# Graph, attention and expert layer in fp32: early V projection reordered, column-paired key-value products, mixture loop reordered

**Profile.** One profiled execution on the slowest core, in us unless ns is written; L12 is line 12 of the kernel. 1 busy time (PEld: TensorE's weight loads), 2 busy tenths in 40 slices (PEclk: granted clock), 3 DMA queues, 4 the chain that ended last, 5 costly groups with the idle time before them and its releaser, 6 DMA issues.

```text
span 1189.5 us, 15052 instructions
## 1 busy us (share of the span) xinstructions
PE 1128.4 (95%) x5547; PEld 972.2 (82%) x5547; DVE 371.7 (31%) x987; ACT 250.2 (21%) x388; POOL 293.9 (25%) x236
## 2 busy tenths in 40 slices
PE   5999999999999999999999887988999999999998
PEld 4886888878899988888777665876699999998887
DVE  5844355656631011322211111343342211111111
ACT  4421111112233343211101001323312111112000
POOL 5002111121132255300043322333304323225000
PEclk9998999999999999999999999999899999999999
DMA  6213011122243565503289766666203212225321
GB/s 232 85 45 103 6 28 55 60 66 66 61 131 110 194 240 204 180 13 129 64 239 278 207 192 195 175 180 183 77 20 110 64 58 58 57 58 186 106 98 71
DMA packets 144516, 139.28 MB, mean 117 GB/s; under 512 B 6635, under 2 KB 120635, under 8 KB 144188
## 3 DMA queue, kind: packets, MB, share of 16 engines
q1 hardware_dynamic: 143148, 135.51, 37.0%
q10 hardware_dynamic: 1296, 2.79, 0.6%
HBM read 102.32 MB, written 35.96 MB: 116 GB/s over the span
## 4 chain that ended last, share of the span: by engine, by line
PE 70%; issue 15%; POOL 7%; DMA 3%; ACT 2%; DVE 2%; SPq 1%; DVEq 0%; POOLq 0%; ACTq 0%
PE ps L1521 9%; PE ps L1522 9%; PE ps L1523 9%; PE ps L1785 6%; PE ps L1786 6%; PE ps L1787 6%; POOL cL L765 5%; PE ps L1832 3%; PE ps L1833 3%; PE ps L1831 3%; DMA woR<-in 3%; PE ps L1531 2%; PE ps L1595 2%; PE ps L1644 2%; PE ps L1646 2%
## 5 line engine op out<-in xcount | busy, mean ns | idle before, releaser
L1521 PE MATMUL ps<-w_hi,xnH 128*128 128x512 f32 x480 | 191.3, 399 | 0.0
L1523 PE MATMUL ps<-w_hi,xnL 128*128 128x512 f32 x480 | 187.6, 391 | 0.0
L1522 PE MATMUL ps<-w_lo,xnH 128*128 128x512 f32 x480 | 187.6, 391 | 0.0
L1523 PEld LDWEIGHTS ps<-w_hi,xnL 128*128 128x128 f32 x480 | 90.5, 189 | 19.3
L1521 PEld LDWEIGHTS ps<-w_hi,xnH 128*128 128x128 f32 x480 | 90.7, 189 | 18.0
L1522 PEld LDWEIGHTS ps<-w_lo,xnH 128*128 128x128 f32 x480 | 90.7, 189 | 17.7
L765 POOL TENSOR_TENSOR cL<-cR,cH 128x1280 fp32r<-128x1280 f32 x20 | 58.4, 2923 | 155.2 <-ACT cH L981 155.2
L715 POOL TENSOR_TENSOR acc<-acc,cw 128x320 f32<-128x320 f32 x40 | 35.4, 884 | 172.7 <-ACT cw L887 171.9
L1644 PE MATMUL ps<-xnH,w_hi 128*128 128x416 f32 (+1 forms) x192 | 70.5, 367 | 2.8 <-DVE mL L1292 2.7
L1646 PE MATMUL ps<-xnH,w_lo 128*128 128x416 f32 (+1 forms) x192 | 69.2, 360 | 0.0
L1645 PE MATMUL ps<-xnL,w_hi 128*128 128x416 f32 (+1 forms) x192 | 69.1, 360 | 0.0
(11 more groups left out here) (312 smaller groups left out, 2072.2 us busy)
## 6 DMA issues: line engine op xcount, KB each, us to landing
cR<-c_d SPq DMA_DIRECT2D x20, 640.0 KB, 5.3
foldin<-in SPq DMA_DIRECT2D x32, 256.0 KB, 2.7
guR<-in SPq DMA_DIRECT2D x16, 512.0 KB, 5.5
c_d<-cw SPq DMA_DIRECT2D x40, 160.0 KB
w_raw<-in SPq DMA_DIRECT2D x12, 512.0 KB, 6.6
xb<-in SPq DMA_DIRECT2D x10, 512.0 KB, 4.5
qs0H<-qT_d SPq DMA_DIRECT2D x10, 512.0 KB, 7.0
qs0L<-qT_d SPq DMA_DIRECT2D x10, 512.0 KB, 7.9
```

Source lines behind the costliest of these rows:

```text
L1521: pe.matmul(target, xnH[:, kc, cols], wH[w][:, kc, :], start=(kc == 0), stop=False)
L1522: pe.matmul(target, xnH[:, kc, cols], wL[w][:, kc, :], start=False, stop=False)
L1523: mm = pe.matmul(target, xnL[:, kc, cols], wH[w][:, kc, :], start=False, stop=(kc == KC - 1))
```

**Old kernel.**

| what | value |
|---|---|
| median of 3 runs | 1190.69 us (1190.27 to 1196.07) |
| profiled execution, its own time | 1191.53 us |
| its span | 1189.5 us, granted TensorE clock 0.982 |
| PE busy | 1128.4 us, 95% |
| DVE, ACT, POOL busy | 371.7, 250.2, 293.9 us |
| PE waits in L1722 (first matmul of `aggregate`), called issue | 18.1 us, 9 times |
| PE waits in L1737 (x2 transposes) for ScalarE's L998 | 13.2 us, 8 times, longest 5.0 us |
| PE waits in L1701 (`mixture`) for the DMA of qs1L | 3.0 us, once |
| PE waits in `columns` and `mixed` (L1644, L1656) | 2.7 and 2.4 us |
| PE L1538 and L1541 (folded biases), 16 instructions each | from 17.53 us, 3.52 us; from 20.98 us, 1.95 us |
| PE L1521, first matmul of the V projection | at 23.61 us |
| PE L1722, first matmul of `aggregate(0)` | at 603.51 us |

**Computes.**

```python
xn = layernorm(x)
# graph part: a count matrix C[row, col] over the edges and the self loops
h = xn @ W.T + b
deg = zeros(N).at[row].add(1.0); dis = deg ** -0.5
gnn = segment_sum((dis[row] * dis[col])[:, None] * h[col], row)      # = dis * (C @ (dis * h))
# mixture (linear attention) part
q, k, v = heads(xn @ Wq.T + bq), heads(xn @ Wk.T + bk), heads(xn @ Wv.T + bv)
q1, k1 = relu(q @ P.T) / 8, relu(k @ P.T) / 8                        # per head
kv = einsum('hsm,hsd->hmd', k1, v)
mix = (q1 @ kv) @ Wo.T + bo
x = x + gnn + mix
# experts
y = layernorm(x); w = routing_weights(y @ Wr)
x = x + sum_e w[:, e] * ((silu(y @ Wg[e]) * (y @ Wu[e])) @ Wd[e])
```

**Change tried.** In the first stage the V projection of tile 0 is ahead of the folded biases on TensorE, each tile's transposes follow the projection instead of leading it, tile 1 is transposed into two other banks, and small loads move from ScalarE's queue to SyncE's. `kv` writes its eight 64x64 blocks with one matmul each, at column position 0 or 64 of the array, in place of four matmuls of 128x128. A weight panel is split on every second of eight steps instead of on four steps in a row. In the mixture loop `load_q(1)` is issued two tiles of h earlier; GpSimd adds the bias before it forms the low part; VectorE adds the graph sum of turn i before the mixture product of turn i + 1; TensorE waits for the low part of the counts only inside the branch that reads it. The normalised x2 is written in two halves, the second into a buffer of its own, so that it no longer waits for the store of x1.

```diff
--- before.py
+++ after.py
@@ -186,17 +186,17 @@
         hL0 = at("hL0", [P, NT, W], F32R, OH + 20480)
         bhb = at("bhb", [P, D], F32, OS + 16896)
         htmp = at("htmp", [P, 2, W], F32, OS + 4096)
-        qsetH = [at("qs0H", [P, KC, P], F32R, OS + 8192), at("qs1H", [P, KC, P], F32R, OXL + 20480),
+        qsetH = [at("qs0H", [P, KC, P], F32R, OS + 8192), at("qs1H", [P, KC, P], F32R, OXL + 4 * 5120),
                  at("qs2H", [P, KC, P], F32R, OW0 + 20480)]
-        qsetL = [at("qs0L", [P, KC, P], F32R, OS + 12288), at("qs1L", [P, KC, P], F32R, OXL + 24576),
+        qsetL = [at("qs0L", [P, KC, P], F32R, OS + 12288), at("qs1L", [P, KC, P], F32R, OXL + 5 * 5120),
                  at("qs2L", [P, KC, P], F32R, OW0 + 24576)]
-        xh = at("xh", [P, 3, W], F32, OXL + 28672)
-        bob = [at("bob0", [P, W], F32, OXL + 34816), at("bob1", [P, W], F32, OW0 + 28672)]
+        xh = at("xh", [P, 3, W], F32, OXL + 6 * 5120)
+        bob = [at("bob0", [P, W], F32, OXL + 36864), at("bob1", [P, W], F32, OW0 + 28672)]
         coff = [OX + 20480, OX + 30720, OW0, OW0 + 10240]
         cR = [at(f"cR{k}", [P, NT, P], F32, coff[k]) for k in range(4)]
         cL = [at(f"cL{k}", [P, NT, P], F32R, coff[k]) for k in range(4)]
         cH = [at(f"cH{k}", [P, NT, P], F32R, coff[k] + 5120) for k in range(4)]
-        xz = at("xz", [P, D], F32, OS + 8192)
+        xz = at("xz", [P, W], F32, OW0 + 30720)
         xt = [at(f"xt{k}", [P, D], F32, OS + (0, 4096, 16384)[k]) for k in range(3)]
         x2H0 = at("x2H0", [P, 4, NP], F32R, OH)
         x2L0 = at("x2L0", [P, 4, NP], F32R, OH + 20480)
@@ -243,6 +243,9 @@
 
         def job_bank(name):
             return bank(2 + JOB[name] % 3)
+
+        def t1_bank(t, h):
+            return bank(6 + h if t == 1 else h)
 
         PAIR = ((0, 1), (5, 6), (2, 3), (4, 7))
         D_BANK = (0, 1, 5, 6, 2, 3, 4, 7)
@@ -406,20 +409,28 @@
 
             for t in range(3):
                 load_x(t)
+            sp.dma_start(srcI[:], src).then_inc(in_edges, 16)
+            sp.dma_start(dstI[:], dst).then_inc(in_edges, 16)
+            sp.dma_start(pbd_s[:], pbd).then_inc(in_const, 16)
+            sp.dma_start(bkc[:], bk_col).then_inc(in_const, 16)
+            sp.dma_start(bqc[:], bq_col).then_inc(in_const, 16)
+            load_x(3)
             for kc in range(2):
                 load_fold(0, kc)
+            load_x(4)
             sp.dma_start(bvb[:], bv[:, 0:W].to_broadcast([P, W])).then_inc(in_bv, 16)
+            load_x(5)
             sp.dma_start(wr[:], wr_t).then_inc(in_bias, 16)
             sp.dma_start(tmp_t[:, 0:1], temp.to_broadcast([P, 1])).then_inc(in_bias, 16)
-            load_x(3)
             sp.wait_ge(bias_ev, 1)
             sp.dma_start(fb_d[:, :], fbrow[:]).then_inc(fb_st, 16)
-            load_x(4)
+            load_x(6)
+            load_fold(0, 2)
             sp.wait_ge(fb_st, 16)
             sp.dma_start(kbb[:], fb_d[:, 0:W].to_broadcast([P, W])).then_inc(in_kb, 16)
-            for kc in range(2, KC):
-                if kc + 3 < NT:
-                    load_x(kc + 3)
+            for kc in range(3, KC):
+                if kc + 4 < NT:
+                    load_x(kc + 4)
                 load_fold(0, kc)
 
 
@@ -525,6 +536,7 @@
                 t, k = i % NT, i // NT * 2 + i % 2
                 if i >= 2:
                     sp.wait_ge(a_done, i - 1)
+                    sp.wait_ge(c_lo, i - 1)
                 sp.dma_start(cR[k][:], c_d[:, :, t * P:(t + 1) * P].rearrange("c q r -> q c r")).then_inc(in_c[i % 2], 16)
 
             def load_half(t):
@@ -540,11 +552,10 @@
             def load_rest(t):
                 if t >= 3:
                     sp.wait_ge(t2_done, 2 * (t - 2))
+                    sp.wait_ge(x1_st[t % 3], 16 * ((4, 3, 3)[t % 3] + t // 3))
                 sp.dma_start(xt[t % 3][:, W:D], x[t][:, W:D]).then_inc(in_rest[t % 3], 16)
 
             def load_sum(t):
-                if t < 3:
-                    sp.wait_ge(x1_st[t], 16 * (4, 3, 3)[t])
                 sp.dma_start(xt[t % 3][:, 0:W], x1_d[t][:, 0:W]).then_inc(in_sum[t % 3], 16)
 
             def store_full(t):
@@ -559,9 +570,10 @@
                     source = wgu_pan[e // 4, g].rearrange("q (k n) -> q k n", n=W)[:, :, e % 4 * P:(e % 4 + 1) * P]
                     sp.dma_start(guR[:, p, g], source).then_inc(in_gu[p][g], 16)
 
+            sp.wait_ge(*made(("h", 1, NT - 3)))
+            load_q(1)
             sp.wait_ge(*made(("h", 1, NT - 1)))
             load_c(0)
-            load_q(1)
             load_half(0)
             sp.dma_start(bob[0][:], bo[:, 0:W].to_broadcast([P, W])).then_inc(in_bo, 16)
             load_c(1)
@@ -577,6 +589,8 @@
                 if 1 <= i <= NT:
                     store_half(i - 1)
                 elif i > NT:
+                    if t == 1:
+                        sp.wait_ge(x1_st[0], 16 * 4)
                     store_full(t - 1)
                 if 1 <= i and i + 1 < 2 * NT:
                     load_c(i + 1)
@@ -588,11 +602,10 @@
                     sp.wait_ge(h_lo, 2 * NT)
                 if 5 <= i < 8:
                     load_rest(i - 5)
+                    load_sum(i - 5)
                 if i == NT:
-                    load_sum(1)
-                    load_sum(2)
-                if i == NT + 1:
-                    load_sum(0)
+                    sp.wait_ge(x1_st[1], 16 * 3)
+                    sp.wait_ge(x1_st[2], 16 * 3)
                 if t >= 2 and t + 1 < NT:
                     load_rest(t + 1)
                     load_sum(t + 1)
@@ -743,8 +756,8 @@
                 if j == 2:
                     pool.wait_ge(dg_max, 1)
                     pool.partition_all_reduce(degi[:, 1:2], degi[:, 0:1], P, RMAX).then_inc(dg_max, 1)
-                if 14 <= j < 18:
-                    panel_lo(0, (j - 14,))
+                if j in (14, 16, 18, 20):
+                    panel_lo(0, ((j - 14) // 2,))
 
             panel_lo(1)
 
@@ -768,8 +781,8 @@
             count_low(0)
             for i in range(2 * NT):
                 if i + 1 < 2 * NT:
+                    add_bias(i + 1)
                     count_low(i + 1)
-                    add_bias(i + 1)
 
 
             def gu_low(e):
@@ -818,11 +831,6 @@
             for piece in range(4):
                 cols = slice(piece * 2 * W, (piece + 1) * 2 * W)
                 act.dma_start(wR[0][:].rearrange("q k n -> q (k n)")[:, cols], wv_pan[0][:, cols]).then_inc(in_w[0][piece], 16)
-            act.dma_start(pbd_s[:], pbd).then_inc(in_const, 16)
-            act.dma_start(bkc[:], bk_col).then_inc(in_const, 16)
-            act.dma_start(bqc[:], bq_col).then_inc(in_const, 16)
-            act.dma_start(srcI[:], src).then_inc(in_edges, 16)
-            act.dma_start(dstI[:], dst).then_inc(in_edges, 16)
 
             def ln1_sqrt(t):
                 act.wait_ge(ln_step, LN_STEPS * t + 4)
@@ -838,7 +846,7 @@
             def x_hi(t, h):
                 act.wait_ge(t1_done, 2 * t + h + 1)
                 act.activation(xnH[:, 4 * h:4 * h + 4, t * P:(t + 1) * P],
-                               bank(h).rearrange("q (k n) -> q k n", k=4), ACT.Copy).then_inc(xh_done, 1)
+                               t1_bank(t, h).rearrange("q (k n) -> q k n", k=4), ACT.Copy).then_inc(xh_done, 1)
 
             def panel_hi(k, piece, use):
                 kcs = slice(2 * piece, 2 * piece + 2)
@@ -851,22 +859,19 @@
                 act.activation(wH[(1, 1, 0, 1)[f]][:, kc, :], job_bank(name), ACT.Copy).then_inc(fold_hi, 1)
 
             ln1_sqrt(0)
+            panel_hi(0, 0, 1)
             ln1_out(0)
-            panel_hi(0, 0, 1)
+            panel_hi(0, 1, 1)
             ln1_sqrt(1)
             ln1_out(1)
             for h in range(2):
                 x_hi(0, h)
-            for piece in range(1, 4):
-                panel_hi(0, piece, 1)
+            panel_hi(0, 2, 1)
+            panel_hi(0, 3, 1)
             ln1_sqrt(2)
-            ln1_out(2)
             for h in range(2):
                 x_hi(1, h)
-            act.wait_ge(bias_mm, 1)
-            for h in range(2):
-                act.activation(fbrow[0:1, h * W:(h + 1) * W], bank(6 + h)[0:1, :], ACT.Copy)
-            act.activation(bqf[:], bank(5, KC), ACT.Copy, scale=1.0 / HD ** 0.5).then_inc(bias_ev, 1)
+            ln1_out(2)
             ln1_sqrt(3)
             for t in range(NT):
                 if t + 2 < NT:
@@ -876,6 +881,11 @@
                     ln1_out(t + 3)
                 if t + 4 < NT:
                     ln1_sqrt(t + 4)
+                if t == 1:
+                    act.wait_ge(bias_mm, 1)
+                    for h in range(2):
+                        act.activation(fbrow[0:1, h * W:(h + 1) * W], bank(6 + h)[0:1, :], ACT.Copy)
+                    act.activation(bqf[:], bank(5, KC), ACT.Copy, scale=1.0 / HD ** 0.5).then_inc(bias_ev, 1)
                 if 1 <= t <= KC:
                     fold_high(0, t - 1)
 
@@ -954,8 +964,8 @@
                 if j == 3:
```

(57 more changed lines are left out.)

**Predicted.** With TensorE 95% busy, only its idle time and own work could give time back. Loop 29 us, q load 4, start 3, column pairs 5 and panel split 2 sum to 43 us, giving 1148 us, range 1135 to 1164 us.

**Outcome.** Change in run time: -4.6%.

The kernel after takes 1137.16 us (median of 4 runs, 1136.36 to 1137.7) against 1191.32 us before: ratio 0.9536, 95% interval 0.9516 to 0.9556. The profiled execution spans 1135.3 us against 1189.5 us, 54.2 us less, at a granted TensorE clock of 0.995 against 0.982.

What follows compares the result with a forecast made beforehand.

Steps and rivals of the forecast that it cites:

- column pairs: Key-value product, 20 calls of 0.89 us, 18 us in all: both column tiles run at once, halving counted as 5 us.
- closed ring: Mixture loop: low part, bias, addition, graph sum, store, load, high part set a 12.7 us turn; opened, the loop becomes TensorE-bound.
- TensorE's wait for the low part: Mixture loop: TensorE no longer waiting for the counts' low part is named as part of opening the loop; no separate size.
- The loop's term: Mixture loop, 600 to 840 us: 31 us of TensorE idle time, adjusted for clock dips and transfers, counted as 29 us.
- a few more: Mixture loop: clock dips beside the idle time cost a few us more than the 31 us idle.
- deduction for transfers: Mixture loop: DMA moves about 200 GB/s and would need some 235 GB/s; a few us may be lost.
- earlier load of q: Second mixture product: removes the 3.0 us wait ahead of it and the slow clock behind it, 4 us.
- The start: Before the first V projection: folded biases, 3.5 us and 1.9 us more, leave the path and return faster, 3 us.
- The doubled number of instructions: Key-value product, slower side: paired products take twice as long for their doubled instruction count, 18 us lost.
- The panel split: Weight panel: spreading its split gives 2 us.

**Why the kernel got faster, and which steps of the prediction held.**

The forecast was 1148 us (1135 to 1164), 43 us below before; measured was 1137.16 us, 54 us below. The direction and the mechanism held; two terms were mis-sized, the loop's too small and the column pairs' too large.

**The main cause is one exchange on GpSimd in the mixture loop.** The prediction's mechanism was that a turn of the loop is a closed ring that the new orders open. Before, the first four steps from aggregate to aggregate still take 10.0 to 10.4 us; then the ring sets the turn, 12.7 us in the one below, of which the trace of before shows each link behind the low part that starts at 652.95 us:

```profile
655.81 1.29 POOL L760 TENSOR_TENSOR xh<-xh,bob 128x512 f32<-128x512 f32 x1
657.13 0.69 DVE L1354 TENSOR_TENSOR xh<-ps,xh 128x512 f32<-128x512 f32 x1 [10.07 <-POOL xh L760]
657.74 0.74 DVE L1359 SCALAR_TENSOR_TENSOR xh<-ps,dis,xh 128x512 f32<-128x512 f32 x1
...
658.88 0.43 SPq L528 DMA_DIRECT2D cR<-c_d  x1
...
664.28 1.27 ACT L981 ACTIVATE cH<-cR 128x1280 fp32r<-128x1280 f32 x1 [11.41 <-DMA cR<-c_d]
```

Low part, bias, addition, sum, store and load issued, 5.4 us of transfer, high part, and the next low part at 665.63. The sum's input from TensorE had been there since 648.6 us; VectorE waited 10.07 us for the bias that stood behind a low part of another turn. With the bias moved ahead of the low part and the rest of the kernel before kept (beside one wait moved for the stores), the kernel took 1149.52 us, and the 20 turns took 191.2 us from first to last aggregate, exactly as with the whole change, against 231.6 us. With the two orders of GpSimd and VectorE put back into the new kernel it took 1184.78 us and those turns 229.9 us, although TensorE there doesn't wait for the low part.

**The step that TensorE's wait for the low part was a part of the gain fell.** The prediction named it beside the ring. Put back alone into the new kernel it left the time at 1137.59 us: once the ring is open the low part is ready 3 to 6 us before it is needed in all turns but the first and the last. With the ring closed the loop took 229.9 us without that wait (in the new kernel with the old orders) against 231.6 us with it; the wait wasn't taken out of the old kernel alone. Beside the bias exchange, VectorE's new order and the split of x2 add nothing either: all loop orders without the split gave 1150.13 us, the bias exchange alone 1149.52 us. The waits of the x2 transposes, 13.2 us before, went to 0.8 us with the bias exchange, since the tiles they wait for came late by the same ring. Whether VectorE's order would open the ring without GpSimd's wasn't tried.

**The loop's term was 29 us and measured 42.3 us.** The prediction took PE's idle time in the loop, 31 us, added "a few more" for the slow clock beside it, and took off more than that for transfers that might not keep up. The whole loop in both traces, before first and after second (window, length, PE, PEld, DVE, ACT, POOL busy, clock, DMA share, GB/s):

```profile
603.50:843.40 239.90, 208.60 (x904) 168.23 (x903) 61.15 (x138) 44.66 (x53) 77.59 (x38) 0.96 0.71 202
```

```profile
591.60:789.20 197.60, 196.98 (x904) 163.40 (x903) 60.47 (x139) 47.38 (x62) 79.19 (x38) 1.00 0.84 246
```

PE's idle time fell from 31.3 to 0.6 us, 30.7 us, and its busy time for the same 904 matmuls from 208.6 to 197.0 us, 11.6 us. Most of the second part is the clock: before, the granted clock fell to its half level (1.2 GHz) four times in the loop, for 20.5 us in all, each time after PE had stood idle for part of the turns before. That is worth up to 10.2 us. In one such stretch the ten matmuls of an aggregate's first half took 3.95 us in place of 2.43 us:

```profile
668.62 3.95 PE L1722 MATMUL ps<-hH,cH 128*128 128x512 f32 x10 [2.45 <-issue]
```

After, it stays at the full level (2.4 GHz). The Trainium skill, "TensorE: Matmul & The Clock Gate", section "What's actually happening", has these same two levels, chosen by how busy the array has been recently; the trace agrees on the levels, 0.427 us from start to start of a 512-column matmul at the half level and 0.227 us at the full one. The deduction for transfers was the rest of the error: the loop now moves 272 GB/s in its first ten turns at a share of 0.92, and no aggregate waits. The low DMA share before was the result of the slow turn, not its cause: exchanging two GpSimd operations, with every transfer as before, brought the turns to the same 9.97 us.

**The earlier load of q: forecast 4 us, measured 4.8 us.** The wait of 3.0 us ahead of the second mixture product is gone, and with it the half clock behind it, in which three matmuls of that product took 1.28 us in place of 0.68 us. From the first mixture product to the first aggregate the three kernels with the old load took 15.9 to 16.2 us, the five with the earlier one 11.0 to 11.1 us.

**The start: forecast 3 us, measured 1.6 us** at the first one-hot matmul. The first projection starts at 16.09 us in place of 23.61 us, and is done 6.4 us sooner, but the folded biases come back behind the second tile with 3.7 us, and the first four matmuls of the projection are now 0.42 to 0.57 us apart, the spacing of the half level, where the biases took that pace before; no clock is recorded that early. Over all traces this start took 103.0 to 103.8 us with the old order and 102.2 to 103.3 us with the new one, so the gain is 1 us or so and no single trace fixes it.

**The column pairs: forecast 5 us, measured about 2 us.** The eight blocks of one call take, as 16 instructions of 64 columns, 0.62 us from first start to the next matmul, against 0.81 us for 8 of 128 columns. But the matmuls on both sides of a call pay for it. One call, before and then after (PE only):

```profile
265.88 0.30 PE L1606 MATMUL ps<-shifted,idq 128*128 128x320 f16 x1
266.01 1.05 PE L1614 MATMUL ps<-ktmp,vst 128*128 128x128 f32 x8
266.82 0.48 PE L1521 MATMUL ps<-w_hi,xnH 128*128 128x512 f32 x1
267.14 0.40 PE L1522 MATMUL ps<-w_lo,xnH 128*128 128x512 f32 x1
```

```profile
263.11 0.30 PE L1619 MATMUL ps<-shifted,idq 128*128 128x320 f16 x1
263.34 0.69 PE L1629 MATMUL ps<-ktmp,vst 128*64 128x64 f32 x16
263.95 0.50 PE L1534 MATMUL ps<-w_hi,xnH 128*128 128x512 f32 x1
264.29 0.39 PE L1535 MATMUL ps<-w_lo,xnH 128*128 128x512 f32 x1
```

The step into the call grew from 0.13 to 0.23 us and the step behind it from 0.32 to 0.34 us, so 0.08 of the 0.20 us remain. The doubled number of instructions, which the prediction feared at 18 us, cost nothing: the group got shorter. The Trainium skill, "TensorEngine Tiling (Array Packing)", section "Key Properties", says that a change of tiling mode drains the engine; the 0.10 us at the entry agrees with it, though no run here separates a drain from another cost of the change of shape. With the old product put back the stretch from the second call to the last two took 1.1 us more. The first call (1.57 to 1.05 us) and the last two in a row (2.21 to 1.82 us) gained more, which makes about 2 us. The whole stretch from the first one-hot matmul to the first degree matmul got 1.9 us shorter.

**The panel split: forecast 2 us.** Put back, its stretch took 1.5 us more. The whole stretch from the degree matmuls to the mixture gained 3.6 us, and it holds everything else that changed there. The waits there hardly changed (5.1 us before, 5.0 us after), but two stretches of half clock of 3.4 us each, one behind the degree matmuls and one at 430 us, are absent after, worth up to 1.7 us each. The first is in all three traces with the old start, old products and old panel split, and in none of the other five, so it goes with the change; neither the old product of keys and values nor the old panel split alone brought it back, and what does wasn't isolated. The second varies from execution to execution: it is missing in two kernels whose code up to there is that of before (the stretch took 245.7 us in both, 0.5 us less), and it stands, at 427 us, in the new kernel with only the loop's orders put back.

**What to carry to other kernels.**

When an engine sits idle in a loop, follow the ring once around by the releasers in the timeline and look for a link that exists only because two independent operations share one in-order engine: the small operation that others wait for goes first, the long one that nobody waits for yet goes second. Count the idle time and the slow-clock time as one price, since both go with the ring, and don't deduct for transfers whose share is low because the loop is slow. A wait that shows up as idle time in front of the main engine need not be what sets the turn: without TensorE's wait for the low part, but with the old orders, the loop took 229.9 us in place of 231.6 us; with the wait kept and the bias ahead of the low part it took 191.2 us. And before a few us are given to an edit, look for stretches of half clock in both traces: one of 3.4 us moved a stage by up to 1.8 us here, as much as the small edits did.

**What the runs showed of the hardware.**

Column-paired fp32 matmuls of 64 columns run at 39 ns each in a row of 16 (0.62 us), against 101 ns for the 128-column ones in a row of 8 (0.81 us), and the step into them is 0.10 us longer once a call. The DMA engines sustained 272 GB/s over 110 us at a share of 0.92, with count tiles still in time for every turn. The stretch from the first router matmul to the end, nearly untouched by the change, took 346.1 us in three traces and 347.9 us in four others that have a half-clock stretch of 3.4 us in it, at 812 to 823 us.
